# Four state-space layers rebuilt on one core: a residual kept centred, no GpSimd work, and TensorE products that nothing reads in two gaps of a layer

## What was changed

The residual is kept centred: the transposes back become products with a matrix `centring` (identity less 1/64), and the means taken away are gathered in `sums` and added after the last layer. So the layer norm has no mean to take. The multiplication with the norm's scale moves from the start of a layer to the end of the one before (for the first layer, ahead of it); the bias is added by one VectorE instruction. GpSimd has no work in a layer; VectorE forms the fourth outer product. Products and transposes go by turns (`to_modes` with `modes_turned`, `from_modes` with `gelu_turned`), half of the copies to `x4` go to VectorE, and the gate products start by halves but all stand ahead of the products back. `spare(7, 3)` and `spare(0, 7)` are 3 and 7 products of 128x512 whose results nothing reads: the first stands at a layer's start (not in the first layer), the second waits for the first outer product and stands ahead of the products from the modes.

```diff
--- before.py
+++ after.py
@@ -246,7 +245,9 @@
         xn1 = cut(28192, 32, D)
         f1 = cut(30240, 32, D)
-        bias_now = cut(32640, D)
+        centring, meaning = cf[:, 0:P], cf[:, P:P + 2]
+        squares4 = work_a[:, 0:2048].rearrange("p (t d) -> p t d", d=D)
+        sums = lnw[:, 5]
@@ -540,28 +541,6 @@
         def _(pool):
             pool.memset(zk, 0.0).then_inc(s["zk_ready"], 1)
             pool.memset(skip[:, :, :], 0.0).then_inc(s["zk_ready"], 1)
-            def centre(l, u):
-                pool.wait_ge(s["mean_ready"], l * POOL_UNITS + u + 1)
-                mean = lnw[:, 0, 8 * u:8 * u + 8].rearrange("p (k a) -> p k a", a=1).broadcast_to([P, 8, D])
-                pool.tensor_tensor(xc4[:, 8 * u:8 * u + 8], unit(us, u), mean, ALU.add).then_inc(s["cen_pool"], 1)
-            def step(l, last=False):
-                for u in range(4):
-                    pool.wait_ge(s["nrm_ready"], l * 4 + u + 1)
-                    pool.tensor_tensor(unit(uu, u), xc4[:, 8 * u:8 * u + 8],
-                                       bias_now.rearrange("p (a d) -> p a d", a=1).broadcast_to([P, 8, D]), ALU.add)\
-                        .then_inc(s["uu_ready"], 1)
-                pool.wait_ge(s["rec_ready"], l + 1)
-                pool.tensor_tensor(by_chunk(m4[:, 1]), xa[:, 0], every_chunk(lax[:, 3]), ALU.mult)\
-                    .then_inc(s["pm_ready"], 1)
-                if not last:
-                    for u in range(POOL_UNITS):
-                        centre(l, u)
-            step(0)
-            with pool.Fori(1, NL - 1) as l:
-                step(l)
@@ -788,26 +767,30 @@
             sqrt(4)
             def squares(l, u):
-                if u < POOL_UNITS:
-                    act.wait_ge(s["cen_pool"], l * POOL_UNITS + u + 1)
-                else:
-                    act.wait_ge(s["cen_ready"], 12 + l * (4 - POOL_UNITS) + u - POOL_UNITS + 1)
-                A(sq4[:, 8 * u:8 * u + 8], xc4[:, 8 * u:8 * u + 8], ACT.Square).then_inc(s["sq_out"], 1)
+                act.wait_ge(s["cen_ready"], 12 + l * 4 + u + 1)
+                A(squares4[:, 8 * u:8 * u + 8], unit(us, u), ACT.Square).then_inc(s["sq_out"], 1)
             def step(l, last=False):
                 act.wait_ge(s["ln_var"], l + 5)
                 A(lnw[:, 3], lnw[:, 2], ACT.Sqrt).then_inc(s["ln_sd"], 1)
-                for k in range(4):
+                def modes_sbuf(k):
                     act.wait_ge(s["xc_ps"], l * 4 + k + 1)
                     A(x4[:, 4 * k:4 * k + 4].rearrange("p g n -> p (g n)"), ps[:, k, :], ACT.Copy)\
                         .then_inc(s["x4_out"], 1)
-                for k in range(4):
+                def imaginary(k):
                     act.wait_ge(s["xm_ps"], l * 4 + k + 1)
                     hp, hh = k // 2, 16 * (k % 2)
                     src = ps[64:128, k, :].rearrange("p (h c) -> p h c", h=16)[:, :, 0:28]
                     A(xa[64 * hp:64 * hp + 64, 1, :, hh:hh + 16, :], src.rearrange("p h (i b) -> p i h b", i=7),
                       ACT.Copy).then_inc(s["xa_out"], 1)
+                modes_sbuf(0)
+                imaginary(0)
+                modes_sbuf(2)
+                for k in range(1, 4):
+                    imaginary(k)
                 for k in range(4):
                     act.wait_ge(s["y_ps"], l * 4 + k + 1)
                     A(yg[:, 4 * k:4 * k + 4, :], ps[:, 4 + k, :].rearrange("p (g t) -> p g t", g=4),
@@ -820,14 +803,10 @@
...
+                for u in range(4):
+                    gate(u)
                 if not last:
-                    squares(l, 0)
-                gate(3)
-                if not last:
-                    for u in range(1, 4):
+                    for u in range(4):
                         squares(l, u)
             step(0)
             with act.Fori(1, NL - 1) as l:
@@ -1153,45 +1132,79 @@
             for k in range(4):
                 ins = mm(ps[:, 4 + k, :], turn, uu[:, 8 * k:8 * k + 8, :].rearrange("p t d -> p (t d)"))
                 ins.then_inc(s["turn_ps"], 1)
-            def step(l):
-                pe.wait_ge(s["uu_ready"], l * 4 + 4)
-                pe.wait_ge(s["vt_in"], l * 16 + 16)
-                for g in range(16):
-                    for q in range(4):
-                        ins = mm(ps[32 * q:32 * q + 32, g // 4, P * (g % 4):P * (g % 4) + P], uu[:, :, 4 * g + q],
-                                 vt[:, 4 * g + q, :])
-                    if g % 4 == 3:
-                        ins.then_inc(s["xc_ps"], 1)
-                for k in range(4):
-                    pe.wait_ge(s["x4_out"], l * 4 + k + 1)
+            def spare(bank, n):
+                pe.nop().then_inc(s["wait_taken"], 1)
+                for i in range(n):
+                    mm(ps[:, bank, :], ident, cst[:, 0:512])
+            def step(l, last=False):
+                def to_modes(k):
+                    for g in range(4 * k, 4 * k + 4):
+                        for q in range(4):
+                            ins = mm(ps[32 * q:32 * q + 32, k, P * (g % 4):P * (g % 4) + P], uu[:, :, 4 * g + q],
+                                     vt[:, 4 * g + q, :])
+                    ins.then_inc(s["xc_ps"], 1)
+                def modes_turned(k):
+                    if k % 2:
+                        pe.wait_ge(s["x4_out_d"], l * 2 + k // 2 + 1)
+                    else:
+                        pe.wait_ge(s["x4_out"], l * 2 + k // 2 + 1)
                     for g in range(4):
                         ins = pe.transpose(ps[:, k, P * g:P * g + P], x4[:, 4 * k + g, :], ident)
                     ins.then_inc(s["xm_ps"], 1)
+                if past(l):
+                    spare(7, 3)
+                pe.wait_ge(s["uu_ready"], l + 1)
+                pe.wait_ge(s["vt_in"], l * 16 + 16)
+                to_modes(0)
+                to_modes(1)
+                modes_turned(0)
+                to_modes(2)
+                modes_turned(1)
+                to_modes(3)
+                modes_turned(2)
+                modes_turned(3)
+                if past(l):
+                    pe.wait_ge(s["mean_out"], l)
                 pe.wait_ge(s["t0_in"], l * 16 + 16)
                 for g in range(16):
                     for q in range(4):
                         pe.matmul(ps[32 * q:32 * q + 32, 4 + g // 4, P * (g % 4):P * (g % 4) + P], uu[:, :, 4 * g + q],
                                   back(t0[:, 4 * g + q, :]), start=g % 4 == 0, stop=False, skip_group_check=True)
+                pe.wait_ge(s["rec_ready"], l + 1)
+                spare(0, 7)
                 pe.wait_ge(s["pt_in"], l * 16 + 16)
-                for g in range(16):
-                    if g % 8 == 0:
-                        pe.wait_ge(s["st_ready"], l * 2 + g // 8 + 1)
-                    for q in range(4):
-                        ins = pe.matmul(ps[32 * q:32 * q + 32, 4 + g // 4, P * (g % 4):P * (g % 4) + P],
-                                        sbt[:, 4 * g + q, :], back(pt[:, 4 * g + q, :]), start=False,
-                                        stop=True, skip_group_check=True)
-                    if g % 4 == 3:
-                        ins.then_inc(s["y_ps"], 1)
-                for k in range(4):
+                def from_modes(k):
+                    if k % 2 == 0:
+                        pe.wait_ge(s["st_ready"], l * 2 + k // 2 + 1)
+                    for g in range(4 * k, 4 * k + 4):
+                        for q in range(4):
+                            ins = pe.matmul(ps[32 * q:32 * q + 32, 4 + k, P * (g % 4):P * (g % 4) + P],
+                                            sbt[:, 4 * g + q, :], back(pt[:, 4 * g + q, :]), start=False,
+                                            stop=True, skip_group_check=True)
+                    ins.then_inc(s["y_ps"], 1)
+                def gelu_turned(k):
                     pe.wait_ge(s["yg_ready"], l * 4 + k + 1)
                     for g in range(4):
                         ins = pe.transpose(ps[:, k, P * g:P * g + P], yg[:, 4 * k + g, :], ident)
                     ins.then_inc(s["t1_ps"], 1)
+                from_modes(0)
+                from_modes(1)
+                gelu_turned(0)
+                from_modes(2)
+                gelu_turned(1)
+                from_modes(3)
+                gelu_turned(2)
+                gelu_turned(3)
                 pe.wait_ge(s["yy_out"], l * 4 + 4)
                 for k in range(4):
                     for g in range(4):
@@ -1213,23 +1226,29 @@
                 def turned_back(u):
                     pe.wait_ge(s["gl_ready"], l * 4 + u + 1)
                     for g in range(4):
-                        ins = pe.transpose(ps[:, u, P * g:P * g + P], gl[:, u, P * g:P * g + P], ident)
+                        ins = mm(ps[:, u, P * g:P * g + P], gl[:, u, P * g:P * g + P], centring)
                     ins.then_inc(s["gt_ps"], 1)
-                pe.wait_ge(s["yt_out_a"], l * 2 + 2)
-                pe.wait_ge(s["yt_out_d"], l * 2 + 2)
```

(165 more changed lines are left out.)

15 lines of the change are left out of this document (5 added, 10 removed).

## What the kernel has to compute

```python
def layer_norm(z, scale, bias, eps=1e-05):
    mu = jnp.mean(z, axis=-1, keepdims=True)
    var = jnp.var(z, axis=-1, keepdims=True)
    return (z - mu) * jax.lax.rsqrt(var + eps) * scale + bias

def s4_block(u, log_dt, Alog, Aim, Cre, Cim, D, Wout, bout):
    ...
    y = jnp.fft.irfft(jnp.fft.rfft(u, n=n) * jnp.fft.rfft(K, n=n), n=n)[..., :Lq]
    y = jax.nn.gelu(y + D[:, None] * u)
    z = jnp.einsum('oh,bhl->bol', Wout, y) + bout[None, :, None]
    z1, z2 = jnp.split(z, 2, axis=1)
    return z1 * jax.nn.sigmoid(z2)
# the layers: for each of 4, x = x + s4_block(layer_norm(x, ...)); width H = 64, modes N = 64
h = h + _L1_attn_ref(_layernorm(h, axis=-1), L1_attn_log_dt, ...)
```

## Baseline

| | before |
|---|---|
| time, median of 3 runs | 1151.99 us (1147.51 to 1155.49) |
| profiled execution | 1153.53 us, span 1151.4 us |
| busy TensorE / VectorE / ScalarE / GpSimd | 60% / 74% / 54% / 4% of the span |
| mean granted clock, whole span | 0.78 |
| four layers | from 707.6 us to 987.5 us of the span |
| 778 to 851 us, one layer: TensorE / VectorE busy | 32.5 us / 53.9 us of 73, granted clock 0.71 |
| 773.0 to 788.3 us, the layer norm: granted clock | 0.51 |
| 795.0 to 800.5 us, transposes and within-chunk products | 1.00 |
| 811.2 to 818.6 us, outer products: granted clock | 0.50 |
| 818.6 to 825.2 us, products from the modes | 0.55 |

### Profiler output for the unedited kernel

How to read it: one execution, slowest core, us unless ns; L and a number is a source line. 1 busy time by engine, 2 the same in 40 slices (tenths; PEclk the granted TensorE clock), 3 DMA queues, 4 the chain that set the end, 5 groups by cost and what they waited for, 6 DMA issues and landing times. The chain is left out here.

```text
span 1151.4 us, 11601 instructions
## 1 busy us (share of the span) xinstructions
PE 689.7 (60%) x4417; PEld 346.7 (30%) x4423; DVE 847.9 (74%) x1110; ACT 620.9 (54%) x550; POOL 43.8 (4%) x37
## 2 busy tenths in 40 slices
PE   4611346576667566576965992464434644468998
PEld 2400112232232232234322331434323343132333
DVE  6789799899799899975466338757678576855443
ACT  5768599999999999952321220233122331232443
POOL 0000000000000000000000002012030120000000
PEclk9565668788789778787996896676666766778999
DMA  7986611432322232232003009393363900100000
GB/s 286 297 317 239 218 37 64 138 112 73 110 103 99 75 109 95 102 107 45 1 0 146 0 12 281 147 291 147 129 165 146 291 0 0 20 1 0 10 10 19
DMA packets 74261, 127.87 MB, mean 111 GB/s; under 512 B 24352, under 2 KB 58912, under 8 KB 70632
## 3 DMA queue, kind: packets, MB, share of 16 engines
q1 hardware_dynamic: 74216, 127.29, 33.0%
HBM read 92.26 MB, written 35.01 MB: 111 GB/s over the span
## 5 line engine op out<-in xcount | busy, mean ns | idle before, releaser
L878 PE MATMUL ps<-big 128*32 128x128 f32 (+6 forms) x1194 | 254.6, 497 | 70.8 <-POOL big L552 59.3
L878 PEld LDWEIGHTS ps<-big 128*32 128x32 f32 (+6 forms) x1200 | 111.2, 172 | 203.2 <-issue 140.9
L1576 DVE TENSOR_TENSOR big<-big 128x4096 f32<-128x4096 f32 x32 | 140.2, 4420 | 16.6 <-ACT big L681 10.4
L674 ACT ACTIVATE big<-work,lnw,prm 128x1024 f32<-128x1024 f32 x128 | 146.7, 1229 | 2.0 <-PE ps L878 1.6
L878 PE MATMUL ps<-big,amp 128*64 128x512 f32 x512 | 124.2, 641 | 0.0
L681 ACT ACTIVATE big<-big,cst 128x8192 f32<-128x8192 f32 x16 | 114.0, 7125 | 1.1 <-DVE big L1566 1.0
L878 PE MATMUL ps<-work 128*64 128x512 f32 (+2 forms) x192 | 68.8, 676 | 49.1 <-DVE work L1370 29.2
L878 PE MATMUL ps<-pos,cf 128*32 128x128 f32 x512 | 26.7, 341 | 117.6 <-ACT pos L690 117.3
L1563 DVE TENSOR_SCALAR big<-work,prm 128x1024 int32<-128x1024 f32 x128 | 94.0, 808 | 0.6
L851 ACT ACTIVATE big<-ps,big 128x512 f32<-128x512 f32 x64 | 43.9, 687 | 67.4 <-PE ps L878 67.3
L1983 DVE TENSOR_TENSOR big<-big,ps 128x512 f32<-128x512 f32 x64 | 44.1, 688 | 47.4 <-ACT big L851 47.0
(11 more groups left out here) (334 smaller groups left out, 1097.6 us busy)
## 6 DMA issues: line engine op xcount, KB each, us to landing
mode_tables_t<-big SPq DMA_DIRECT2D x16, 1024.0 KB, 5.4
pos<-mode_tables_t SPq DMA_DIRECT2D x32, 512.0 KB, 3.5
mode_tables<-pos SPq DMA_DIRECT2D x32, 512.0 KB, 2.6
big<-mode_tables_t SPq DMA_DIRECT2D x4, 4096.0 KB, 13.4
big<-mode_tables SPq DMA_DIRECT2D x4, 4096.0 KB, 12.4
big<-taps SPq DMA_DIRECT2D x4, 4096.0 KB, 26.3
pos<-rates_and_turns SPq DMA_DIRECT2D x16, 512.0 KB, 7.8
big<-rates_and_turns SPq DMA_DIRECT2D x4, 2048.0 KB, 13.7
```

Of the source, the lines that this page charges most:

```text
L674: ins = A(eb[p][:, j, sc], xq[:, j], ACT.Exp, scale=prm[:, b, st + j, 9 + sc:10 + sc], bias=lsw[:, sc:sc + 1])
L878: return pe.matmul(out, lhsT, rhs, start=start, stop=stop)
L1576: TT(w, w, q, ALU.mult).then_inc(par["mul_done"][p], 1)
```

## Forecast, written ahead of the run

The prediction took the serial chain of engines waiting for each other as the bound, each cut counting four times. 17 + 8 + 9 + 6 − 14 = 26 us, 28 with less VectorE blocking, so 1124 us, range 1107 to 1141.

## Measured

Change in run time: -1.2%.

| | before | after |
|---|---|---|
| time, median | 1153.04 us (4 runs) | 1138.93 us (4 runs, 1137.42 to 1139.59) |
| ratio to before | | 0.9882 (95% interval 0.9844 to 0.992) |
| span of the profiled execution | 1151.4 us | 1136.9 us |
| the four layers, first variance to last sum | 707.56 to 987.48, 279.9 us | 711.46 to 972.73, 261.3 us |
| second layer, variance to variance | 71.50 us | 65.38 us |

A forecast was written before the change was run, and what follows sets the result against it.

The forecast's parts named there:

- The head: Variance to first product of each layer: 10.4 us becomes 6.1, so 4.3 less, four times, 17 us.
- The terms that were named: In the head: root and inverse 0.9 us, four multiplications of 0.68 us, one addition at about 2.3 us.
- Up to the modes: Products to the modes: clock expected low again; turns alone save about 2 us a layer, 8 us.
- The recurrence, unchanged: Recurrence in the four layers: forecast difference 0.
- 2 us for less blocking of VectorE: Added to the whole sum: a little for less VectorE blocking, taking 26 us to 28.
- Outer products to `yy`: Products from the modes: 3.97 instead of 6.54 us, copies start two turns early; 9 us in all.
- the forecast's net of 2.3 us: Gain per layer from the modes, after seven spare products end 3 us past the operands.
- Gate products sooner, 6 us: Gate products start 0.9 us sooner, 4 us; the first layer's run at the full clock, 2 us.
- given back 14: Tail order and scale multiplication about 1.6 us in three layers; last layer 5 us; preparation ahead of first layer 4 us.
- The rival, no rise of the clock and 1157 us: Seven spare products take 12 us, later ones stay slow: 8 us a layer more, about 1157 us; no separate chance.

## Looking back

### Why the kernel got 14.1 us faster and not 28

The measured outcome first. The kernel went from 1153.04 to 1138.93 us (ratio 0.9882, 0.9844 to 0.992), and the gain is the head of each layer: from the variance to the first product 10.38 us passed before and 5.94 after (second layer), 18.2 us over four layers. It comes from two things. VectorE's multiplications by the norm's scale left the head, and GpSimd's four additions of the bias became one VectorE instruction of 2.29 us. With the bias alone put back on GpSimd the heads were 8.5 us longer, a little under half of the 18.2, and the changed kernel took 1149.99 us, 11.1 more. In the head GpSimd is slower itself (6.20 us for the four) and VectorE's multiplications beside it took 4.63 us in place of 2.50. The other 9.7 us are put down to the scale multiplications, which no run put back alone.

By stages the four layers gained 18.2 us in the head, 3.3 from there to the recurrence, 1.3 from the outer products to the last copy of `yy` (the result of GELU, transposed) and 5.7 up to the gate products, 28.5 us in all. They gave back 2.7 in the recurrence and 7.2 in the tail, and the preparation ahead of the first layer cost 3.9.

Point by point:

- **The head: one VectorE addition in place of GpSimd's four, and no scale multiplications, 17 us.** Right: 4.3 us a layer was forecast, 4.44 measured in the second. The terms that were named add up to 5.9 us a head, not to the 6.1 of the forecast; 5.94 was measured.
- **Up to the modes: products and transposes by turns, 8 us, with the clock low again.** The clock was low: the first 64 products took 3.74 us at half clock although three spare products stood ahead of them. But the stage gave 3.3 us, not 8. The 2 us a layer are right for the second layer (2.3) and were counted four times. In the kernel before, the stage took 12.1 us in the second layer and 12.3 in the fourth, where VectorE's four copies to `xa` took 4.93 and 5.17 us, and only 9.5 and 10.3 in the first and third, with copies of 2.85 and 3.03.
- **The recurrence, unchanged, and 2 us for less blocking of VectorE.** Wrong: 44.4 us became 47.1 over four layers. With the turns it starts in every layer while the within-chunk products still read their weights (before, in two of four), and its first operations took 0.82 and 0.87 us in the second layer in place of 0.42. With weights side by side in these products all such operations took 0.42 to 0.43 us, the recurrence 42.8 us, and the kernel 1129.83 us. Not all of those 9.1 us were lost by this change: before it, the copies to `xa` already ran beside the same products (up to 2.53 us for one of VectorE, whose median is 0.73), and 2.4 of them lie outside the four layers.
- **Outer products to `yy`: the products from the modes at full clock, 9 us.** This is the step that failed most: it gave 1.3 us. The delay itself was foreseen (seven spare products in 8.2 us, 3 past the operands; measured 8.55 and 3.4). Two terms were mis-sized. The 6.54 us at half clock that the full clock was to save is the second layer's; the four layers took 5.37, 6.54, 5.54 and 6.46 us, at a mean granted clock of 0.68, 0.55, 0.66 and 0.55, as it rose earlier in two of them. So the old stage was 2.3 us shorter than four times the second layer's. And by turns the last copy of `yy` ended 7.67 us after the first of these products in every layer, where the forecast's net of 2.3 us left room for 6.3 (10.8 before, less 2.2 for the later start and 2.3): 5.5 us over four layers. TensorE worked through products and transposes without a gap for 6.5 us, and the last copy of VectorE ended 1.1 us later. The two together make up the 7.7 us that were missing here.
- **What the seven spare products are worth.** The forecast took them as a net gain of their stage. They are a loss: without them the kernel took 1134.47 us, with three 1127.01 us, with seven 1138.93. The full clock is worth 7.5 us if it costs no waiting; the four products too many cost 11.9 (6.9 and 9.5 us in the layers alone). With three the time is 3 us from the forecast, but by another road, and that doesn't make the sum right.
- **Gate products sooner, 6 us; given back 14.** Each part is right within 2 us, by offset in the tail. The tail cost 7.2 us, 6.8 of them in the last layer (18.57 us against 11.74; 5 were forecast), where VectorE waits 2.8 us for the products for the means and its four additions then take 2.5 us. The other three layers cost 0.3 in all, where some 3 were forecast: in the third, too, the first gate products had run at half clock before (3.68 us against 1.94), which the forecast had for the first alone. With the old order of gate products and products back the kernel took 1133.53 us, but the four tails were only 2.2 us shorter.
- **The rival, no rise of the clock and 1157 us.** It didn't come: the granted clock was back at 1.00 by 811 us, 5 us after the first spare product.

What is left open: whether the three early spare products gain or lose up to 3 us in the changed kernel. Without them the median was 1138.41 us, over 1135.43 to 1142.12. Nor was the scale multiplication, or either of the two changes to turns, put back alone.

The SBUF page of the Trainium skill (SBUF — State Buffer, section "SBUF: two separate sides") has VectorE and GpSimd share a port pair as an exclusive lock that is held for a whole instruction. By that rule an operation of VectorE with two SBUF inputs waits for an operation of GpSimd that reads SBUF and started first. The trace agrees: of VectorE's four multiplications the two ahead of GpSimd's first addition took 0.69 and 0.68 us, and the two that started during an addition 1.75 and 1.74.

### What to carry to other kernels

Products that only warm TensorE's clock have to be over when the operands of the real ones are there, and not long before: count them at the low clock from the row of a product that started cold, and compare where they end with where the operands are ready. Three at 1.6 us fitted one gap here and gave 7.5 us; four more took 11.9 away. In the other gap the same three were of no measured use where they ended 2.5 us before the operands, cut the first 64 products to 2.2 us where they ended 0.85 us before, and cost more than they gave where they ended 2.3 us after. A stage's cold price is to be read in every turn of the loop, not in one, and an overlap that a reorder creates has to be checked for what each side does to the other.

### What the runs showed of the hardware that was not expected

- Weights that TensorE reads at a stride slow the other engines' work in SBUF. Beside 128 products whose 32 columns of weights lie 64 elements apart, the first VectorE operations of the recurrence, on 128x256, took 0.81 to 1.04 us each, and beside the same products with neighbouring columns 0.42 to 0.43, as alone; a copy of ScalarE took 0.93 and 0.54. The Trainium skill (SBUF — State Buffer, section "SBUF: two separate sides") states that TensorE, ScalarE and VectorE's own port pair never wait on anyone. Here the measurement of ScalarE's copy differs from it, and decides for this pattern.
- The clock's rise and fall lag behind the work. In the changed kernel the granted clock rose to full at the end of three products, stayed at 1.00 over 2.5 us in which TensorE did nothing, and fell to 0.50 within half a microsecond of the next products' start.
- GpSimd beside VectorE costs both: four additions of 128x512 took GpSimd 6.20 us, and the four multiplications beside them 4.63 in place of 2.50.
